# Delta's order of work, early expert weights and idle products in a twelve-stage float32 kernel

## The edit

Quantised stage: 12 and 30 idle products ahead of two waits. Experts: the first couple is sent for from group 8 of the padded attention on and the second after its last group was sent, into on-chip memory of context rows that are no longer needed; the folded attention sends for couple 2 and three quarters of couple 3. Delta: 24 of 162 taps go to VectorE, the taps between the products are dealt out anew, each level's edge matrix is made one level ahead, each half of the inverse has its own semaphore, the statistics are taken branch by branch, four of the six gate products run ahead of the statistics, some small VectorE steps are merged, and 4, 9, 5 and 15 idle products are put in.

```diff
 # quantised stage, tensor
                     last.then_inc(st("lot_mm"), 1)
+                idle_products(pe, K, mm_gate, 12)
                 pe.wait_ge(st("h_q"), 1)
...
                     last.then_inc(st(done), 1)
+                idle_products(pe, K, tr, 30)
                 pe.wait_ge(st("o_q"), 1)
 # padded attention, sync
-                flash.sync(sp)
+                def ring_ahead(g):
+                    if AHEAD_FROM <= g < AHEAD_FROM + 4:          # AHEAD_FROM = 8
+                        sp.wait_ge(st("attended"), groups_in(SLOT))
+                        half = (g - AHEAD_FROM) % 2
+                        (K.ring.fetch_w1 if g - AHEAD_FROM < 2 else K.ring.fetch_w2)(sp, 0, [half])
+                flash.sync(sp, ring_ahead)
+                sp.wait_ge(st("attended"), groups_in(2 * SLOT))
+                K.ring.fetch_w1(sp, 1)
+                K.ring.fetch_w2(sp, 1)
 # folded attention, sync
-                for p in range(SLOTS - 1):
+                for p in range(2, SLOTS):
                     K.ring.fetch_w1(sp, p)
-                    K.ring.fetch_w2(sp, p)
+                    K.ring.fetch_w2(sp, p, range(2) if p < SLOTS - 1 else range(1))
 # experts, sync
-                K.ring.fetch_w1(sp, SLOTS - 1)
-                K.ring.fetch_w2(sp, SLOTS - 1)
+                K.ring.fetch_w2(sp, SLOTS - 1, range(1, 2))
 # delta, tensor
+                idle_products(pe, K, b[6], 4)
                 pe.wait_ge(st("ln_done"), 1)
...
+                idle_products(pe, K, b[6], 9)
                 pe.wait_ge(st("silu"), 1)
...
-                filter_some(22)
+                filter_some(11)
                 pe.wait_ge(st("unit"), 1)
...
-                filter_some(24)
+                filter_some(28)
                 for n in range(1, LEVELS):
                     pe.wait_ge(st("E"), n)
+                    pe.wait_ge(st("inv"), n)
...
-                    filter_some(4)
+                    filter_some(6 if n < LEVELS - 1 else 0)
                     pe.wait_ge(st("EI"), n)
+                    pe.wait_ge(st("inv_rows"), n)
                     for hd in range(HEADS4):
-                        pe.matmul(b[5][:, hd * P:(hd + 1) * P], inv[:, 1, hd], EI[:, hd], start=True, stop=True)
+                        last = pe.matmul(b[5][:, hd * P:(hd + 1) * P], inv[:, 1, hd], EI[:, hd], start=True, stop=True)
+                    last.then_inc(st("IEI_mm"), 1)
+                    for hd in range(HEADS4):
                         last = pe.matmul(b[6][:, hd * P:(hd + 1) * P], EI[:, hd], inv[:, 1, hd], start=True, stop=True)
-                    last.then_inc(st("IEI_mm"), 1)
-                    filter_some(8)
+                    last.then_inc(st("IEI_rows_mm"), 1)
+                    filter_some(8 if n < LEVELS - 2 else len(taps_in_turn))
...
+                for c in range(DC):
+                    for k in range(DC):
+                        pe.matmul(gate_in[c], w1[:, k, c * P:(c + 1) * P], hT[:, k]..., start=k == 0, stop=False)
+                idle_products(pe, K, b[6], 5)
                 pe.wait_ge(st("stats"), 1)
...
-                    last = product(pe, b[c]..., [(w1[:, k, cols], hT[:, k]...) for k in range(DC)] + [(W["w1s"]..., statsT[:, :])])
-                last.then_inc(st("gate_mm"), 1)
+                    pe.matmul(gate_in[c], W["w1s"]..., statsT[:, :], start=False, stop=True).then_inc(st("gate_mm"), 1)
...
                 last.then_inc(st("logits_mm"), 1)
+                idle_products(pe, K, b[7], 15)
                 pe.wait_ge(st("o"), 1)
 # delta, vector: level n
                 for n in range(1, LEVELS):
-                    dve.tensor_tensor(E[:, :], A[:, 1], repeat(joinT[:, n], HEADS4), ALU.mult).then_inc(st("E"), 1)
+                    tap_some(1)
                     dve.wait_ge(st("EI_mm"), n)
                     dve.tensor_copy(EI[:, :], two(b[4][:, :])).then_inc(st("EI"), 1)
+                    if n + 1 < LEVELS:
+                        edges(n + 1)
+                    ...            # taps of VectorE and statistics of v in levels 1 to 5, the filters' copy in level 6
                     dve.wait_ge(st("IEI_mm"), n)
...
+                dve.wait_ge(st("z_filters"), 1)
+                sums(filters, rows_of(filters))
                 dve.wait_ge(st("u_mm"), 1)
                 dve.tensor_copy(u[:, :], b[1][:, 0:D]).then_inc(st("u"), 1)
-                dve.wait_ge(st("filtered"), len(taps_in_turn))
-                link(dve.tensor_copy(z[:, 0:2]..., b[7][:, :]))
+                squares(filters, rows_of(filters))
                 dve.wait_ge(st("delta_mm"), 1)
+                sums(found, heads_of(b[1][:, D:2 * D]))
+                squares(found, heads_of(b[1][:, D:2 * D]))
```

More of the change, by code:

```diff
@@ L1031, in __init__, with sync @@
         self.at = st.psum("attended", 1)[:, 0:D]
-    def sync(self, sp):
+    def sync(self, sp, meanwhile=None):
         st = self.st
@@ L1045, in sync @@
                              ).then_inc(st(f"rows_in{b}"), 16)
+            if meanwhile is not None:
+                meanwhile(g)
     def tensor(self, pe):
@@ L1180, with groups_in @@
 PADDED_SPEC = [("w", DC * D), ("b", D), ("keypos", GROUP), ("qpos", 1)]
+AHEAD_FROM = 8
+def groups_in(floats):
+    return -(-floats // (TILE * (D + 1)))
 def stage_padded_xattn(nc, K, T):
@@ L1447, with __init__ @@
 QUARTERS, QUARTER = 4, 32
+SLOT = SLOT_W1 + SLOT_W2
 class ExpertRing:
-    def __init__(self, nc, T, w1, w2, spare):
+    def __init__(self, nc, T, places):
         self.T = T
[L1456 to L1459, removed]
+        self.w1 = [place[:, 0:SLOT_W1].rearrange("p (a c n) -> p a c n", a=2, n=WIDE) for place in places]
+        self.w2 = [place[:, SLOT_W1:SLOT_W1 + SLOT_W2].rearrange("p (a c n) -> p a c n", a=2, n=D) for place in places]
         self.w1_in = [semaphore(nc, f"w1_in{n}") for n in range(2 * SLOTS)]
@@ L1465, in turn, with fetch_w1, fetch_w2 @@
         return (p, 1) if p < SLOTS else (SLOTS + p % SLOTS, p // SLOTS)
-    def fetch_w1(self, eng, p):
-        for a in range(2):
+    def fetch_w1(self, eng, p, halves=range(2)):
+        for a in halves:
             eng.dma_start(self.w1[p % SLOTS][:, a], self.T["moe_w1"][2 * p + a].rearrange("(c p) f -> p c f", p=P)).then_inc(self.w1_in[self.turn(p)[0]], 16)
-    def fetch_w2(self, eng, p):
-        for a in range(2):
+    def fetch_w2(self, eng, p, halves=range(2)):
+        for a in halves:
             eng.dma_start(self.w2[p % SLOTS][:, a], self.T["moe_w2"][2 * p + a].rearrange("(c p) f -> p c f", p=P)).then_inc(self.w2_in[self.turn(p)[0]], 16)
@@ L2086, with vector_taps @@
               ("joinT", LEVELS * P)]
+VECTOR_LONG = 14
 def filter_taps():
-    return [(kind, c, k) for kind, rows, length in (("conv", 3 * DC, CONV), ("long", DC, LONG), ("short", DC, SHORT))
-            for c in range(rows) for k in range(length)]
+    taps = [("conv", c, k) for c in range(3 * DC) for k in range(CONV)]
+    taps += [("long", c, k) for c in range(DC) for k in range(LONG - (VECTOR_LONG if c == DC - 1 else 0))]
+    return taps
+def vector_taps():
+    return [("short", c, k) for k in range(SHORT) for c in range(DC)] + [("long", DC - 1, k) for k in range(LONG - VECTOR_LONG, LONG)]
 DIAGONALS = 40
@@ L2123, in stage_delta @@
         A = st.sb("A", [P, 2, HEADS4, P])
-        E = st.sb("E", [P, HEADS4, P])
+        E = st.sb("E", [P, 2, HEADS4, P])
+        short_sum = st.sb("short_sum", [P, DC, P])
+        long_sum = st.sb("long_sum", [P, P])
+        floors = st.sb("floors", [P, HEADS4, 4])
+        weights = st.sb("weights", [P, 4, HEADS4])
+        bias2 = st.sb("bias2", [P, 16])
         inv = st.sb("inv", [P, 2, HEADS4, P])
@@ L2144, in stage_delta @@
         b = [st.psum(f"bank{i}", 1) for i in range(8)]
+        gate_in = [b[i][:, :].rearrange("p (h k) -> p h k", k=P) for i in (0, 2)]
         def two(ap):
@@ L2231, in _ @@
                 last.then_inc(st("delta_mm"), 1)
+                for c in range(DC):
+                    for k in range(DC):
+                        pe.matmul(gate_in[c], w1[:, k, c * P:(c + 1) * P], hT[:, k].unsqueeze(1).to_broadcast([P, HEADS4, P]),
+                                  start=k == 0, stop=False)
+                idle_products(pe, K, b[6], 5)
                 pe.wait_ge(st("stats"), 1)
@@ L2238, in _ @@
                 for c in range(DC):
[L2239 to L2242, removed]
-                last.then_inc(st("gate_mm"), 1)
-                pe.wait_ge(st("gateT"), 1)
+                    pe.matmul(gate_in[c], W["w1s"][0:GATE_IN, c * P:(c + 1) * P], statsT[:, :], start=False, stop=True).then_inc(st("gate_mm"), 1)
+                pe.wait_ge(st("gateT"), DC)
                 for hd in range(HEADS4):
-                    last = product(pe, b[2][:, hd * 4:hd * 4 + 4], [(gateT[:, c, hd * P:(hd + 1) * P], w2[:, c]) for c in range(DC)])
+                    last = product(pe, b[6][:, hd * 4:hd * 4 + 4], [(gateT[:, c, hd * P:(hd + 1) * P], w2[:, c]) for c in range(DC)])
```

(116 more changed lines are left out.)

34 lines of the change are left out of this document (16 added, 18 removed).

## The computation

```python
# quantised feed-forward: act_qdq rounds by the maximum of the whole tensor
x = act_qdq(x)
up, gate = act_qdq(x @ dequant(w_up).T), act_qdq(x @ dequant(w_gate).T)
gate = act_qdq(gate * fixed_qdq_u16(sigmoid(gate)))
return act_qdq(gate * up) @ dequant(w_down).T

# padded cross attention over 12544 context rows
scores = where(mask, -1e13, q @ ctx.T / 16);  return softmax(scores) @ ctx @ W.T + b

# sixteen experts, top-1, at most 8 rows each
idx = argmax(softmax(x @ Wg)); h = relu(dispatched @ w1[e]); expert_out = h @ w2[e]

# delta attention, 4 heads of 64 (chunked in the reference; one block of 128 in the kernel)
q, k, v = (silu(causal_dwconv(hs @ W_, conv_w_)) for each)       # 4 taps a channel
inv = solve_triangular(eye + A, eye);  delta = attn @ (inv @ (v * beta))
short, long = fir(v, 5 taps), fir(v, 64 taps)
gate_in = concat([hs, stats(short), stats(long), stats(delta), stats(v)])  # stats: mean, var, mean|x|, l2
logits = gelu(gate_in @ mlp_w1 + b1) @ mlp_w2 + b2
p = softmax(logits / temp) * (1 - 2 * FLOOR) + floor
o = p0*short + p1*long + p2*delta + p3*v + sigmoid(res)*short
return (o * rsqrt(mean(o*o) + 1e-5) * rms_w) @ Wo
```

## Baseline

| what | before |
|---|---|
| time, median of 3 runs (lowest to highest) | 1636.85 us (1633.9 to 1637.8) |
| the profiled execution: own time, span | 1644.92 us, 1643.1 us |
| granted TensorE clock, mean over the span | 0.949 |
| busy over the span: PE, DVE, ACT | 88%, 56%, 47% |
| quantised stage, start to start of the next | 396.4 to 444.4 us |
| padded attention | 444.4 to 552.1 us |
| folded attention | 552.1 to 591.5 us |
| experts | 591.5 to 660.8 us |
| delta | 1267.1 to 1378.2 us |

### Profiler output for the unedited kernel

One profiled execution on the slowest core, in us unless ns is written; L12 is line 12 of the kernel. 1 busy time (PEld: TensorE's weight loads), 2 busy tenths in 40 slices (PEclk: granted clock), 3 DMA queues, 4 the chain that ended last, 5 costly groups with the idle time before them and its releaser, 6 DMA issues. The chain is left out here.

```text
span 1643.1 us, 29275 instructions
## 1 busy us (share of the span) xinstructions
PE 1447.5 (88%) x11290; PEld 1088.7 (66%) x11290; DVE 927.8 (56%) x2767; ACT 765.9 (47%) x1801; POOL 82.0 (5%) x74
## 2 busy tenths in 40 slices
PE   6998999976599788899999999999996876678996
PEld 6978979953367553477777777777765863556764
DVE  4654545555576421477777777777774454343434
ACT  5744535423022221376666666666666931212222
POOL 2310000000000000200000000000000000000000
PEclk9999999997699998899999999999999997889998
DMA  8945414211153399311000101100001104106760
GB/s 312 325 137 224 154 64 162 90 39 66 56 185 112 104 396 387 143 35 35 35 36 35 36 35 35 35 36 35 2 1 52 76 1 179 47 0 224 269 250 4
DMA packets 66010, 182.79 MB, mean 111 GB/s; under 512 B 5200, under 2 KB 47184, under 8 KB 64464
## 3 DMA queue, kind: packets, MB, share of 16 engines
q1 hardware_dynamic: 65152, 172.50, 29.0%
q10 hardware_dynamic: 720, 8.42, 1.2%
HBM read 180.38 MB, written 0.52 MB: 110 GB/s over the span
## 5 line engine op out<-in xcount | busy, mean ns | idle before, releaser
L1952 ACT ACTIVATE cross_s<-cross_s,cross_shift 128x896 f32<-128x896 f32 x224 | 215.1, 1031 | 39.8 <-DVE cross_shift L2036 39.8
L1946 ACT COPY cross_eT<-cross_ring 128x512 f32<-128x512 f32 x280 | 153.2, 591 | 143.1 <-PE cross_ring L1874 143.1
L1874 PEld LDWEIGHTS cross_ring<-consts,cross_s 128*128 128x128 f32 x1568 | 168.2, 141 | 56.3 <-issue 44.2
L1874 PE MATMUL cross_ring<-consts,cross_s 128*128 128x128 f32 x1568 | 196.9, 277 | 6.1 <-ACT cross_s L1952 6.1
L2027 DVE CUSTOM_DVE_ANT_0 cross_s<-cross_scores,cross_mask,cross_top 128x448 f32<-128x448 f32 x224 | 141.3, 681 | 85.0 <-PE cross_scores L1866 85.0
L436 ACT ACTIVATE slots_probs<-slots_scores,slots_bias,ctx_rinv 128x128 f32<-128x128 f32 x294 | 130.2, 460 | 113.4 <-DVE slots_bias L484 113.4
L155 PE MATMUL slots_scores<-slots_qkT,slots_ctxT 128*128 128x128 f32 x1176 | 142.5, 280 | 11.4 <-DMA slots_ctxT<-in_ctxT 10.6
L155 PEld LDWEIGHTS slots_scores<-slots_qkT,slots_ctxT 128*128 128x128 f32 x1176 | 140.8, 196 | 15.5 <-DMA slots_ctxT<-in_ctxT 11.7
L2027 DVE CUSTOM_DVE_ANT_0 cross_s<-cross_scores,cross_mask,cross_half_max 128x448 f32<-128x448 f32 x224 | 141.3, 681 | 13.3 <-PE cross_scores L1866 13.2
L386 PE MATMUL slots_attended<-ctx_rows,slots_probs 128*128 128x257 f32 x588 | 135.1, 380 | 1.2 <-DVE slots_pooled L498 1.1
L1866 PE MATMUL cross_scores<-cross_keysT,cross_qz 32*128 32x448 f32 x896 | 121.8, 590 | 5.0 <-DVE cross_half_max L2027 3.7
(11 more groups left out here) (770 smaller groups left out, 2105.5 us busy)
## 6 DMA issues: line engine op xcount, KB each, us to landing
slots_ctxT<-in_ctxT SPq DMA_DIRECT2D x42, 896.0 KB, 4.6
ctx_rows<-in_ctx_rows SPq DMA_DIRECT2D x28, 896.0 KB, 7.3
ring_w<-in_moe_w SPq DMA_DIRECT2D x24, 1024.0 KB, 11.5
cross_ctxT<-in_ctxT SPq DMA_DIRECT2D x13, 896.0 KB, 4.5
padded_ctxT<-in_ctxT SPq DMA_DIRECT2D x12, 896.0 KB, 4.6
plain_ctxT<-in_ctxT SPq DMA_DIRECT2D x12, 896.0 KB, 4.7
local_layers<-in_w_local SPq DMA_DIRECT2D x2, 4806.0 KB, 14.8
weights_region<-in_moe_w SPq DMA_DIRECT2D x8, 1024.0 KB, 11.9
```

The source lines that it names most:

```text
L1874: last = pe.transpose(bank(("turn", u, t))[:, j * P:(j + 1) * P], s_buf[:, u % 2, j, t * P:(t + 1) * P], K.ident)
L1946: act.copy(eT[:, u % 2, t], bank(item)).then_inc(st("emptied_act"), 1)
L1952: act.activation(rows, rows, ACT.Exp, bias=shift[:, u % 2, j:j + 1], scale=SCALE).then_inc(st("exp"), 1)
```

## Measured

The edit saved 1.4% of the run time.

| what | before | after |
|---|---|---|
| time, median (lowest to highest), 4 runs each | 1637.32 us (1633.9 to 1644.09) | 1617.78 us (1615.14 to 1620.34) |
| ratio after / before, 95% interval | | 0.986 (0.9832 to 0.9889) |
| the profiled execution: own time, span | 1644.92, 1643.1 us | 1620.34, 1618.1 us |
| granted TensorE clock, mean over the span | 0.949 | 0.965 |
| busy over the span: PE, DVE, ACT | 88%, 56%, 47% | 91%, 58%, 47% |

The kernel is faster by 19.5 us in the medians. The ratio in the table is not the quotient of the two medians, which is 0.988. Stage times here are taken from starts to a hundredth of a us and then rounded, each for itself. The two profiled spans differ by 25.0 us: 18.7 of them lie in the delta stage, 5.6 in the local attention behind it, which the change does not touch, and the two other stages that were changed show nothing.

A forecast was written before the change was run, and what follows sets the result against it. Quantised products were taken as bound by a low clock, experts by weight transfers, delta by waits behind taps and gate products. Successive stages' gains add: 5, 5.5 and 19 us, 29.5 in all, giving 1607 us; range 1597 to 1620.

The forecast's parts named there:

- Delta, 19 us forecast: Delta stage: rearranged taps, inverse levels, statistics, gate products, merged steps and a faster last product together save 19 us.
- Taps taken from in front of the heads' transposes: Delta stage: heads' transposes stood behind 22 taps, VectorE waited 5.59 us, of which about 4 us go.
- The levels of the inverse: Delta stage: the levels stay bound by TensorE's taps, about 6 us each, and give 1 us.
- The statistics by branch: Delta stage: taking the statistics branch by branch saves about 3 us.
- The gate products run ahead: Delta stage, statistics' mark to logits: 10.99 of 13.5 us wait for gate products; four of six run ahead save 7.5.
- The merged steps: Delta stage: merging small VectorE steps saves 1.7 us.
- The last product at full clock: Delta stage's end: the last product running at full clock saves 1.5 us.
- Quantised stage, 5 us forecast: Gate and down products: idle products holding the clock save 2.3 and 3.1 us, transposes under 1; counted as 5 us.
- Experts, 4 us forecast: Expert stage: sending 8 MB early removes just the backlog ahead of the fifth couple's weights, about 4 us.
- Folded stage's end, 1.5 us forecast: Folded attention's end, held by the queue that issues transfers: freeing it gives 1.5 us more.

## Looking back

### Why the total came out in the range, with two of three places wrong

The main cause of the 19.5 us is the new delta stage: it fell from 111.0 to 92.4 us, and to 91.1 us without any of its idle products, so the gain is that of the rearranged work. With the change's other two parts alone the ratio to the kernel before was 0.9992 (0.9972 to 1.0011); with the delta part alone it was 0.9908 (0.9876 to 0.9940). The two multiply to 0.990 where the whole measured 0.986; the intervals overlap, and the rest was not followed. The forecast was 29.5 us less, from 5 us in the quantised stage, 5.5 in the folded and expert stages and 19 in the delta stage. The measured 1617.8 us lies 10 us above that sum and 2 us below the upper end of the range: the width of the range carried it.

- *Delta, 19 us forecast: 18.7 measured, with offsetting errors in its terms, so that the sum fits is in part luck.* In three other kernels with the same delta code the stage took 94.5 to 97.0 us, which is 14.0 to 16.5 us less than before. Of the terms only the first was tested by itself; the others are read from the milestones of the stage. Taps taken from in front of the heads' transposes were put at 4 us and gave 4.9; putting 11 of them back alone cost 4.6 us. The levels of the inverse were put at 1 and gave 2.6. The statistics by branch were put at 3, and the part from the last level to the statistics' mark (VectorE's step that hands the statistics on) gave 5.2: VectorE's waits there, 4.2 us before, are gone, 2.7 of them for the last 14 taps, which the new dealing of taps moved away. The gate products run ahead were put at 7.5 and gave 4.6. The step that failed there was "10.99 of them waiting for the gate products": that wait also held the products of the statistics, the Gelu and the logits' products, and the four products that run ahead had taken only 5.6 us of it. Without the delta stage's idle products this part gained 5.8; the five idle products that stand in it ended 2.4 us after the statistics were ready and cost 1.1 net. The merged steps were put at 1.7, and their part gave 1.6. The last product at full clock was put at 1.5 and gave nothing: it did take 1.13 instead of 2.08 us, but the fifteen idle products ahead of it ran 1.5 us past the data.
- *Quantised stage, 5 us forecast: nothing that can be told from the spread.* The step that failed was "If the idle products hold the clock, 2.3 and 3.1 us go": the prediction saw the gaps of 2 to 4 us that they leave before the data, and counted nearly all the gain nonetheless. In the profiled execution the gaps were 3.39 and 4.01 us, and the gate and down products took 5.20 and 5.38 us instead of 5.49. Five executions with these 12 and 30 idle products took 43.7 to 48.4 us for the stage, two without any 46.2 and 48.0. With 20 and 39 idle products, which left no gap, the gate product took 2.85 us, the down product 2.86, and the stage 42.9 us; 1.4 us of that came from data that were ready earlier in that execution. The mechanism of the forecast was right and the rows of idle products too short.
- *Experts, 4 us forecast: nothing.* The step that failed was "removes just the backlog that stood ahead of the fifth couple, about 4 us by my estimate". Less stood ahead indeed: from 592 to 604 us the DMA engines showed a busy share of 0.29, against 1.05 from 591 to 604 us before. But from the issue of the first refill to the product of couple 6 it took 30.19 us before and 30.04 after, so the backlog did not delay the refills. The prediction does not say how it came to 4 us. What is left between the first refill and the steady 10.4 us a couple fits the start of the refills themselves: after the change the second half of the first one was issued 5.0 us behind the first half, when the place came free, and the transfers ran at 326 GB/s from 607 to 617 us against 399 later; that was not tested by itself. That the refills bind is shown by the run in which one couple's 4 MB were not sent for: couple 7's product began 5.3 us earlier and the stage lost 4.4 us.
- *Folded stage's end, 1.5 us forecast: right, but hidden by the clock.* VectorE's wait for the next stage fell from 2.02 to 0.52 us. But the stage's own first four idle products, at the full clock in 1.97 us before, took 3.46 us in this execution, and the transposes behind them came that much later; the stage took 39.8 us instead of 39.4. In the one execution with the early weights in which these four took 1.97 us again, the stage took 37.9.

The local attention, untouched, was 5.6 us shorter in the profiled execution. Over all profiled executions it took 113.2 us twice behind the old delta stage, and 107.6 to 112.6 us in six behind the new one. The times follow the clock: with the same instructions the stage's granted clock was 0.83 in the two of 113.2 us, 0.85 in the two of 112.6, 0.87 in the two of 109.1, and 0.89 and 0.90 in those of 107.8 and 107.6. Why the clock was higher behind the new delta stage was not tried.

### What to carry to other kernels

Read a stage by its milestones: where a consumer waits behind work that nobody is waiting for (here filter taps ahead of transposes, gate products behind statistics they do not need), moving the work is worth what that work takes, and no more of the wait; where it was tested alone, with the taps, it reached the end of the stage almost whole (4.6 of 4.9 us). Idle products paid here only where they reached up to the data: rows that ended 3 to 4 us early bought nothing that could be told from the spread, and rows that run past the data delay it by what they overrun (1.5 to 2.9 us at the delta stage's end). One profile of a stage that sits near such a gap is one draw. Sending data earlier helps a ring only if it moves the first refill or takes away one of the transfers behind it; an idle stretch of the DMA engines ahead of it is no gain by itself.

### What the runs showed of the hardware

The granted clock had two levels in short stretches, 0.50 and 1.00, that is 1.2 and 2.4 GHz. The windows of the changed kernel around the delta stage's end show it low while TensorE is fully busy (columns: stretch, its length, busy us and instructions of PE, PEld, DVE, ACT and POOL, granted clock, DMA share, GB/s):

```profile
1330.00:1334.00 4.00, 2.33 (x19) 2.00 (x19) 3.59 (x9) 0.00 (x0) 0.00 (x0) 1.00 0.00 0
1334.00:1338.00 4.00, 4.00 (x12) 2.56 (x12) 3.76 (x12) 0.00 (x0) 0.00 (x0) 0.57 0.00 0
1335.00:1336.00 1.00, 1.00 (x4) 0.70 (x4) 0.93 (x4) 0.00 (x0) 0.00 (x0) 0.50 0.00 0
1338.00:1342.00 4.00, 4.00 (x15) 2.56 (x14) 1.49 (x9) 1.51 (x2) 0.00 (x0) 1.00 0.00 0
```

TensorE was busy 2.33 of 4 us up to 1334, and the clock was down for most of the four us after that, in which it never paused; 0.57 is the mean of the two levels over that stretch, and the line below it shows the low level alone. The gate products that were to run for free took 4.78 us there, where as many records of that shape took 2.74 us at the full clock in the quantised stage. The Trainium skill, TensorE: Matmul & The Clock Gate, section "What's actually happening", states that a gate passes either half or all of the pulses, by how busy the array has lately been; the two levels in these windows agree.

The same code differs from one execution to the next. The delta stage with all its idle products took 92.4, 94.6, 97.0 and 94.5 us in four kernels: the changed one, the delta part alone, that with 20 and 39 idle products in the quantised stage, and that without one couple's transfers. In the last three the four idle products at its start met the low clock, as here with the delta part alone (timelines of TensorE and VectorE):

```profile
1264.27 3.75 PE L171 MATMUL delta_bank<-consts 128*128 128x256 f32 x8 [0.99 <-PEq L1811]
...
1269.13 5.16 PE L155 MATMUL delta_bank<-delta_hT,weights_region 128*128 128x128 f32 x24 [0.68 <-DVE delta_hT L2339]
...
1280.27 4.05 PE L171 MATMUL delta_bank<-consts 128*128 128x256 f32 x18
1284.16 0.38 PE L2207 MATMUL delta_bank<-consts,delta_vT 128*128 128x128 f32 x2
```

```profile
1281.70 0.42 DVE L2356 TENSOR_TENSOR delta_vT<-delta_bank,delta_act_sig 128x256 f32<-128x256 f32 x1
```

They took 3.75 us instead of 1.96, and the products behind them 5.16 instead of 2.92. That alone costs little: in the kernel without the delta stage's idle products these products took 5.46 us, and the heads' copy still began at 21.3 us. The nine idle products behind them cost more. They began later and ended 2.0 us after their data were ready (1282.12), and the heads' copy began at 23.6 us instead of 21.3. In the other two it began at 23.1 and 23.5 us, and at the end of all three the fifteen ran 2.8 to 2.9 us past the data instead of 1.5. In the quantised stage the gate product behind twelve idle products took 2.85 us after a pause of 1.64, 4.44 after 2.24, 5.47 after 2.79, 5.49 after 3.00 and 5.20 after 3.39. Without idle products it took 4.43 us after a pause of 7.27 and 5.49 after 7.38, so the pause alone does not fix the time. The pause ends 1.9 us behind the start of the first reduction across partitions on GpSimd, which began 10.1 to 11.9 us into the stage; why that differs was not tried.
